# Attention of a gated cross-attention block with queries in natural layout: scores in 64x64 array tiles, values packed on GpSimd and multiplied in 128x64 array tiles

## The chip, the cores and the metric

The kernel runs on the 8 cores of one Trainium2 chip. Each core takes 8 of the 64 sequences of the batch and a full copy of the weights, and no core waits for another. The metric is the device time of the slowest core, in microseconds (us). A core has TensorE (PE, with PEld for its weight loads), VectorE (DVE), ScalarE (ACT), GpSimd (POOL), and SyncE (SP), which here issues every DMA.

## What is computed

```python
x = x + tanh(g_xattn) * attention(layernorm(x), ctx, ctx)   # 64 sequences of 64 tokens, D = 256
x = x + tanh(g_ffn)   * ffn(layernorm(x))

# attention: 16 heads of 16, causal, softmax(q k^T / 4) v; queries are the normed x itself,
#            keys and values are the context itself (no projections)
# ffn:  probs = softmax(x @ w_router); the 4 largest of 16, renormalised -> combine
#       moe  = sum over experts e of combine[:, e] * (silu(x @ w_gate[e]) * (x @ w_up[e])) @ w_down[e]   # width 128
#       shared = (silu(x @ w_sh_gate) * (x @ w_sh_up)) @ w_sh_down                                       # width 704
#       out  = moe + sigmoid(x @ w_sh_expert_gate) * shared
```

All arrays are float32.

## The kernel before

A core's 8 sequences are 4 **pairs** (0 to 3) of 128 tokens. Pairs 0 and 1 are group 0, pairs 2 and 3 group 1. Each pair goes through attention and routing, and each group then through 22 **chunks** of the feed-forward part (16 experts and 6 pieces of the shared one).

Attention of a pair takes these steps. DVE norms x and writes it into `x_norm` with zeros between the two sequences (`center1`, L668, two instructions of 64 rows). PE transposes that in four pieces (L868), ACT copies them to `q_t` (L541). PE makes the scores in four float32 matmuls of 128x128 by 256 columns (`score`, L882) against `k_block`, which the host has laid out with zeros, so that one matmul serves four heads of both sequences. The first two matmuls fill the bank of heads 0 to 7 ("half 0"), the others that of half 1, and each half has its own semaphore. DVE masks each half and takes row maxima (`mask`, L682 and L686), POOL subtracts them (`shift`, L474), ACT takes the exponential (L548), PE transposes (`turn`, L898), ACT copies the result back into `k_block` (L555), and PE multiplies with the values (`value`, L907, eight matmuls of 66 columns: two heads of two sequences and two columns of ones, whose products are the softmax sums). DVE takes the reciprocal and scales (`scale`, L696 and L701, one L701 for each sequence). Residual, second norm, transposes (`project`, L916) and the router (`route`, L925) follow.

The feed-forward weights come in 22 DMAs (`raw`, four buffers; "weight 7" is the eighth). ACT rounds each to `w_hi` (L589), and the remainders are taken by DVE or, for weights 6, 15 and 18, by POOL (`wgu_lo`, L326) and by POOL (`wd_lo`, L505). A buffer is loaded again only when both remainders of its last content are made. Every feed-forward product is then three matmuls (L858 to L860).

Each engine runs its instructions in the order of the table `STEPS` and its companions: every step has a time by which the program sorts it, so the order is fixed when the kernel is built. In SP's queue the keys of pair 2 (`load_keys`, L340) wait for the last value product of pair 0, and the keys of pair 3 for that of pair 1. The values of pairs 2 and 3 (`load_values`, L346) go into the same two buffers. On ACT, the exponential of pair 2, half 0, stands ahead of the copy of the spread router weights (`spread_copy`, L580) and of the tanh of chunk 1 (L602). The router weights of a group are also stored to memory and loaded back spread over all partitions (`spread`, L376), and POOL multiplies them into each chunk (`weigh`, L496).

`warm` (L998) issues matmuls on zeros whose results nobody reads.

## Time and profile before

| | us |
|---|---|
| median of 3 runs (155.74 to 162.01) | 156.09 |
| span of the profiled execution, slowest core (core 1) | 154.5 |
| median run above that span | 1.6 |
| spans of the 8 cores | 149.2 to 154.5 |
| PE, DVE, POOL, ACT busy on core 1 | 132.6, 116.5, 75.8, 64.9 |

The profile is of one execution, on its slowest core. Its span runs from the first to the last instruction; what the device time has beyond it lies around the program. Times in the rows are counted from the start of the span. A row of the timeline gives start, duration, engine, line, operation, output and inputs, and in brackets how long the engine stood idle ahead of it and what ended that idle time. Two of PE's records make one float32 matmul; a transpose is one record.

### The profile page before, as it was taken

What the parts mean: (1) busy time and instruction counts of PE and PEld (TensorE: products, weight loads), DVE (VectorE), ACT (ScalarE), POOL (GpSimd) and SP (SyncE); (2) the same over time, 40 slices, a digit from 0 to 9 for tenths busy, and PEclk for the clock granted to TensorE, in tenths of its full rate; (3) what the DMA queues carried; (4) which work ended last, traced back from release to release, by engine and by line L of the source; (5) the groups of instructions that cost most, each with busy time, mean ns of one, the idle gap of its engine ahead of it and who ended that gap; (6) DMA issues with size and microseconds to landing.
All of it is one profiled execution on the core that took longest, in us unless ns stands there. A gap on an engine that the chain in (4) does not pass through costs nothing.

```text
span 154.5 us, 2865 instructions; the slowest of 8 cores (149.2 to 154.5 us)
## 1 busy us (share of the span) xinstructions
PE 132.6 (86%) x991; PEld 123.1 (80%) x991; DVE 116.5 (75%) x300; ACT 64.9 (42%) x153; POOL 75.8 (49%) x100
## 2 busy tenths in 40 slices
PE   6651997599699999686799989499999999999992
PEld 2331786478699999585799889499999999999991
DVE  5637689969998959999998999964787556655572
ACT  3115491514269735635382562141433322333330
POOL 4508353456269258953489776341523444333420
PEclk9998799659999999999879999969999999999999
DMA  3789407328554657643427100006233400000002
GB/s 76 261 259 297 168 1 225 116 61 243 180 189 125 108 165 197 245 140 103 121 85 225 34 0 0 0 9 210 96 103 105 123 15 4 2 0 0 4 0 68
DMA packets 7186, 16.85 MB, mean 109 GB/s; under 512 B 1058, under 2 KB 2564, under 8 KB 7172
## 3 DMA queue, kind: packets, MB, share of 16 engines
q1 hardware_dynamic: 7172, 16.67, 36.0%
q8 instruction: 8, 0.13, 0.3%
q14 instruction: 6, 0.05, 0.1%
HBM read 16.11 MB, written 0.56 MB: 108 GB/s over the span
## 4 chain that ended last, share of the span: by engine, by line
PE 41%; DVE 28%; DMA 10%; issue 9%; POOL 5%; ACT 2%; SPq 2%; DVEq 0%; POOLq 0%; ACTq 0%
DMA raw<-in_weights 10%; PE ffn_ps L858 8%; PE ffn_ps L860 8%; PE ffn_ps L859 8%; DVE h_lo L806 5%; DVE wgu_lo L326 4%; DVE act L789 3%; PE att_ps L858 3%; PE att_ps L860 3%; PE att_ps L859 3%; PE att_ps L882 2%; POOL act L496 2%; PE ffn_ps L882 2%; DVE act L793 2%; DVE scores L682 2%
## 5 line engine op out<-in xcount | busy, mean ns | idle before, releaser
L858 PE MATMUL ffn_ps<-x2t_hi,w_hi 128*128 128x256 f32 x172 | 50.2, 292 | 0.0
L860 PE MATMUL ffn_ps<-x2t_hi,wgu_lo 128*128 128x256 f32 x172 | 49.0, 285 | 0.0
L859 PE MATMUL ffn_ps<-x2t_lo,w_hi 128*128 128x256 f32 x172 | 48.9, 284 | 0.0
L496 POOL TENSOR_TENSOR act<-act,spread 128x256 f32<-128x256 f32 x32 | 26.8, 839 | 36.2 <-DVE act L793 25.5
L858 PEld LDWEIGHTS ffn_ps<-x2t_hi,w_hi 128*128 128x128 f32 x172 | 33.6, 195 | 0.2
L859 PEld LDWEIGHTS ffn_ps<-x2t_lo,w_hi 128*128 128x128 f32 x172 | 33.3, 194 | 0.0
L860 PEld LDWEIGHTS ffn_ps<-x2t_hi,wgu_lo 128*128 128x128 f32 x172 | 33.3, 194 | 0.0
L789 DVE SCALAR_TENSOR_TENSOR act<-act,ffn_ps 128x256 f32<-128x256 f32 (+2 forms) x45 | 18.4, 410 | 14.9 <-ACT act L602 14.6
L614 ACT ACTIVATE h_hi<-act 128x256 fp32r<-128x256 f32 (+2 forms) x45 | 18.3, 408 | 25.2 <-POOL act L496 22.4
L602 ACT ACTIVATE act<-ffn_ps 128x256 f32<-128x256 f32 (+1 forms) x44 | 16.6, 377 | 27.1 <-PE ffn_ps L860 27.0
L806 DVE TENSOR_TENSOR h_lo<-act,h_hi 128x256 fp32r<-128x256 f32 (+2 forms) x45 | 24.2, 541 | 5.0 <-ACT h_hi L614 5.0
L589 ACT ACTIVATE w_hi<-raw 128x768 fp32r<-128x768 f32 x21 | 17.4, 840 | 13.2 <-DMA raw<-in_weights 13.2
L505 POOL TENSOR_TENSOR wd_lo<-raw,w_hi 128x256 fp32r<-128x256 f32 (+1 forms) x22 | 19.1, 883 | 5.3 <-ACT w_hi L589 5.3
L793 DVE TENSOR_TENSOR act<-act,ffn_ps 128x256 f32<-128x256 f32 (+2 forms) x45 | 18.6, 415 | 1.5
L326 DVE TENSOR_TENSOR wgu_lo<-raw,w_hi 128x512 fp32r<-128x512 f32 (+1 forms) x19 | 16.5, 875 | 2.2 <-ACT w_hi L589 2.1
L496 POOL TENSOR_TENSOR act<-act,spread_sh 128x256 f32<-128x256 f32 (+1 forms) x11 | 8.9, 805 | 13.0 <-DVE act L793 13.0
L858 PE MATMUL ffn_ps<-w_hi,h_hi 128*128 128x256 f32 (+1 forms) x44 | 13.2, 299 | 0.0
L859 PE MATMUL ffn_ps<-wd_lo,h_hi 128*128 128x256 f32 (+1 forms) x44 | 12.8, 290 | 0.0
L860 PE MATMUL ffn_ps<-w_hi,h_lo 128*128 128x256 f32 (+1 forms) x44 | 12.7, 288 | 0.0
L858 PE MATMUL att_ps<-w_hi,h_hi 128*128 128x256 f32 (+1 forms) x44 | 12.3, 281 | 0.0
L860 PE MATMUL att_ps<-w_hi,h_lo 128*128 128x256 f32 (+1 forms) x44 | 12.2, 277 | 0.0
L859 PE MATMUL att_ps<-wd_lo,h_hi 128*128 128x256 f32 (+1 forms) x44 | 12.2, 277 | 0.0
(111 smaller groups left out, 215.8 us busy)
## 6 DMA issues: line engine op xcount, KB each, us to landing
raw<-in_weights SPq DMA_DIRECT2D x21, 384.0 KB, 3.7
spread<-combine_rows SPq DMA_DIRECT2D x7, 512.0 KB, 4.5
k_block<-in_keys SPq DMA_DIRECT2D x4, 512.0 KB, 5.7
v_block<-in_values SPq DMA_DIRECT2D x4, 264.0 KB, 7.2
resid<-in_x SPq DMA_DIRECT2D x4, 128.0 KB, 5.4
out<-resid SPq DMA_DIRECT2D x4, 128.0 KB, 1.8
spread_sh<-combine_rows SPq DMA_DIRECT2D x2, 128.0 KB, 5.2
raw<-in_last_gate_up SPq DMA_DIRECT2D x1, 128.0 KB, 2.6
```

What stands on the lines that cost most here:

```text
L326: return engine.tensor_tensor(wgu_lo[:, i, 0:width], raw[:, i % STAGING, 0:width], wgu_hi[:, i, 0:width].bitcast(f32), ALU.subtract)
L496: nc.gpsimd.tensor_tensor(act[0:rows, n % HIDDEN, :], act[0:rows, n % HIDDEN, :], weight, ALU.mult).then_inc(weighted, 1)
L505: nc.gpsimd.tensor_tensor(wd_lo[0:n, i, :], raw[0:n, slot, CHUNK_WIDTH:], wd_hi[0:n, i, :].bitcast(f32), ALU.subtract).then_inc(wd_lo_made, 1)
L589: nc.scalar.activation(w_hi[:, i, :], raw[:, slot, :], ACT.Copy).then_inc(w_hi_made, 1)
L602: nc.scalar.activation(act[0:rows, n % HIDDEN, :], gate_up_ps[n % DEPTH][0:rows, 0, :], ACT.Tanh, scale=0.5).then_inc(tanh_ready, 1)
L614: nc.scalar.activation(h_hi[0:rows, slot, where], act[0:rows, slot, where], ACT.Copy)\
L789: nc.vector.scalar_tensor_tensor(out=a[:, where], in0=a[:, where], scalar=1.0, in1=gate[:, where], op0=ALU.add, op1=ALU.mult).then_inc(gat ...
L793: nc.vector.tensor_tensor(a[:, where], a[:, where], up[:, where], ALU.mult).then_inc(upped, 1)
L806: nc.vector.tensor_tensor(h_lo[0:rows, slot, where], act[0:rows, slot, where], h_hi[0:rows, slot, where].bitcast(f32), ALU.subtract)\
L858: nc.tensor.matmul(out_ap, a_hi, b_hi, start=first, stop=False, skip_group_check=True)
L859: nc.tensor.matmul(out_ap, a_hi, b_lo, start=False, stop=False, skip_group_check=True)
L860: return nc.tensor.matmul(out_ap, a_lo, b_hi, start=False, stop=last, skip_group_check=True)
```

## The change

Queries stay in natural layout: one L668 of 128 rows writes `x_norm`, two transposes turn it, and ACT copies 256 columns. Keys are loaded by four DMAs of 64 partitions per pair (128 KB each), out of the same host array, so that a head's features stand on the partitions on which the transposed queries have them. The scores are eight matmuls of 64 rows by 64 columns by 256: tile row `half`, tile column `b` (the sequence). Values arrive in `v_raw`; a new POOL step `pack` copies their 512 columns of data, without the ones, into `v_block`, where DVE has written the columns of ones once. The value products are sixteen matmuls of 128 rows by 64 columns by 34, one for each head pair and sequence, and `scale` needs one L701 for both sequences. The host arrays are the same.

```diff
 VCOLS = 2 * 2 * HD + 2
+VTHIN = 2 * HD + 2
+SPAN = QUARTERS * SEQ
     "Pool": {
+        "pack": (-25.0, -19.0, -9.0, 4.0),
         "root1": (-29.5913, -29.0913, -17.1325, -12.4006),
         "shift0": (-21.36, -18.995, -5.0063, 15.9937),
...
-        x_norm = sb("x_norm", [128, 2, QUARTERS, 2, SEQ])
-        q_t = sb("q_t", [128, 2, QUARTERS, 128])
-        k_block = sb("k_block", [128, 2, QUARTERS, QUARTERS, SEQ])
+        x_norm = sb("x_norm", [128, 2, D])
+        q_t = sb("q_t", [128, 2, KC, PAIR])
+        k_block = sb("k_block", [128, 2, KC, 2, SPAN])
         scores = sb("scores", [128, HEADS, SEQ])
         row_max = sb("row_max", [128, HEADS])
         probs = sb("probs", [128, HEADS, SEQ])
-        v_block = sb("v_block", [128, 2, HEADS // 2, VCOLS])
+        v_raw = sb("v_raw", [128, 2, HEADS // 2, VCOLS])
+        v_block = sb("v_block", [128, 2, 2, HEADS // 2, VTHIN])
...
             def load_keys(p):
                 after(sp, valued[1], p - 1)
-                sp.dma_start(k_block[:, p % 2, :, :, :].rearrange("p c h k -> p (c h k)"), keys_in[p])\
-                    .then_inc(keys_loaded[p % 2], 16)
+                for q in range(2):
+                    for b in range(2):
+                        source = keys_in[p, b * SEQ:(b + 1) * SEQ, :].rearrange("i (k q n) -> i k q n", k=KC, q=2)
+                        sp.dma_start(k_block[q * SEQ:(q + 1) * SEQ, p % 2, :, b, :], source[:, :, q, :])\
+                            .then_inc(keys_loaded[p % 2], 16)
             def load_values(p):
-                after(sp, valued[1], p - 1)
-                sp.dma_start(v_block[:, p % 2, :, :].rearrange("p j v -> p (j v)"), values_in[p])\
+                after(sp, values_packed, p - 1)
+                sp.dma_start(v_raw[:, p % 2, :, :].rearrange("p j v -> p (j v)"), values_in[p])\
                     .then_inc(values_loaded[p % 2], 16)
...
+            def pack(p):
+                pool.wait_ge(values_loaded[p % 2], 16 * (p // 2 + 1))
+                after(pool, valued[1], p - 1)
+                nc.gpsimd.tensor_copy(
+                    v_block[:, p % 2, :, :, 0:2 * HD],
+                    v_raw[:, p % 2, :, 0:4 * HD].rearrange("p j (b d) -> p b j d", b=2)).then_inc(values_packed, 1)
...
-                if p == 0:
-                    ve.wait_ge(x_norm_zeroed, 1)
-                for b in range(2):
-                    rows = slice(b * SEQ, (b + 1) * SEQ)
-                    last = nc.vector.tensor_scalar(
-                        x_norm[rows, p % 2, :, b, :], resid[rows, p, :].rearrange("p (c n) -> p c n", c=QUARTERS),
-                        moments[rows, p, 0:1], rstd[rows, p:p + 1], ALU.subtract, ALU.mult)
-                last.then_inc(queries_normed, 1)
+                nc.vector.tensor_scalar(x_norm[:, p % 2, :], resid[:, p, :], moments[:, p, 0:1],
+                                        rstd[:, p:p + 1], ALU.subtract, ALU.mult).then_inc(queries_normed, 1)
...
-                for b in range(2):
-                    rows = slice(b * SEQ, (b + 1) * SEQ)
-                    last = nc.vector.tensor_tensor(
-                        attended[rows, half * 128:(half + 1) * 128]
-                        .rearrange("p (j h d) -> p j h d", j=4, h=2),
-                        pv[rows, :, 2 * HD * b:2 * HD * (b + 1)].rearrange("p j (h d) -> p j h d", h=2),
-                        inv_sum[rows, part].rearrange("p (j h) -> p j h", h=2)
-                        .unsqueeze(3).broadcast_to([SEQ, 4, 2, HD]), ALU.mult)
-                last.then_inc(scaled[half], 1)
+                nc.vector.tensor_tensor(
+                    attended[:, :].rearrange("p (k q j h d) -> p q k j h d", k=KC, q=2, j=2, h=2)[:, half],
+                    pv[:, :, 0:2 * HD].rearrange("p (k j) (h d) -> p k j h d", k=KC, h=2),
+                    inv_sum[:, part].rearrange("p (k j h) -> p k j h", k=KC, j=2)
+                    .unsqueeze(4).broadcast_to([128, KC, 2, 2, HD]), ALU.mult).then_inc(scaled[half], 1)
...
-            nc.vector.memset(x_norm[:, :, :, :, :], 0.0).then_inc(x_norm_zeroed, 1)
+            nc.vector.memset(v_block[:, :, :, :, 2 * HD:VTHIN], 0.0).then_inc(sums_zeroed, 1)
+            ve.wait_ge(sums_zeroed, 1)
+            for h in range(2):
+                nc.vector.memset(v_block[h * SEQ:(h + 1) * SEQ, :, :, :, 2 * HD + h:2 * HD + h + 1], 1.0)\
+                    .then_inc(sums_filled, 1)
...
-                for c in range(QUARTERS):
+                for c in range(KC):
                     last = nc.tensor.transpose(banks(p)["queries"][:, c * 128:(c + 1) * 128],
-                                               x_norm[:, p % 2, c, :, :].rearrange("p b n -> p (b n)"), ident[:, :])
+                                               x_norm[:, p % 2, c * 128:(c + 1) * 128], ident[:, :])
...
-                te.wait_ge(keys_loaded[p % 2], 16 * (p // 2 + 1))
-                for half in range(2):
-                    if before is not None:
+                te.wait_ge(keys_loaded[p % 2], 16 * 4 * (p // 2 + 1))
+                if before is not None:
+                    for half in range(2):
                         te.wait_ge(scaled[half], before + 1)
-                    for c in (2 * half, 2 * half + 1):
-                        last = nc.tensor.matmul(
-                            banks(p)["scores"][half][:, (c % 2) * 256:(c % 2 + 1) * 256], q_t[:, p % 2, c, :],
-                            k_block[:, p % 2, c, :, :].rearrange("p h k -> p (h k)"), start=True, stop=True)
-                    last.then_inc(scored[half], 1)
+                for k in range(KC):
+                    for b in range(2):
+                        for half in range(2):
+                            rows, tokens = slice(half * SEQ, (half + 1) * SEQ), slice(b * SEQ, (b + 1) * SEQ)
+                            last = nc.tensor.matmul(
+                                banks(p)["scores"][half][tokens, k * SPAN:(k + 1) * SPAN], q_t[rows, p % 2, k, tokens],
+                                k_block[rows, p % 2, k, b, :], start=True, stop=True, skip_group_check=True)
+                            if k == KC - 1 and b == 1:
+                                last.then_inc(scored[half], 1)
...
             def value(p, half):
-                te.wait_ge(values_loaded[p % 2], 16 * (p // 2 + 1))
+                te.wait_ge(values_packed, p + 1)
+                if p == 0:
+                    te.wait_ge(sums_filled, 2)
                 te.wait_ge(turned_copied[half], p + 1)
                 for j in range(4 * half, 4 * half + 4):
-                    last = nc.tensor.matmul(
-                        banks(p)["values"][half][:, (j % 4) * VCOLS:(j % 4 + 1) * VCOLS],
-                        p_t[:, p % 2, j, :], v_block[:, p % 2, j, :], start=True, stop=True)
+                    for b in range(2):
+                        tokens = slice(b * SEQ, (b + 1) * SEQ)
+                        last = nc.tensor.matmul(
+                            banks(p)["values"][half][tokens, (j % 4) * VTHIN:(j % 4 + 1) * VTHIN],
+                            p_t[:, p % 2, j, tokens], v_block[:, p % 2, b, head_pair(j), :], start=True, stop=True,
+                            skip_group_check=True)
                 last.then_inc(valued[half], 1)
```

POOL's queue gets the new step four times. This is the stretch from the second norm of pair 0 to the first `weigh`. Before:

```order
L466 TENSOR_TENSOR rstd<-rstd,minus_half 128x1 x2
L505 TENSOR_TENSOR wd_lo<-raw,w_hi 128x256 x3
L326 TENSOR_TENSOR wgu_lo<-raw,w_hi 128x512
L505 TENSOR_TENSOR wd_lo<-raw,w_hi 128x256
L474 TENSOR_TENSOR probs<-scores,row_max 128x512
L496 TENSOR_TENSOR act<-act,spread 128x256
```

and now:

```order
L489 TENSOR_TENSOR rstd<-rstd,minus_half 128x1 x2
L528 TENSOR_TENSOR wd_lo<-raw,w_hi 128x256 x2
L482 COPY v_block<-v_raw 128x16x32
L528 TENSOR_TENSOR wd_lo<-raw,w_hi 128x256
L337 TENSOR_TENSOR wgu_lo<-raw,w_hi 128x512
L528 TENSOR_TENSOR wd_lo<-raw,w_hi 128x256
L497 TENSOR_TENSOR probs<-scores,row_max 128x512
L519 TENSOR_TENSOR act<-act,spread 128x256
```

The copy of pair 2's values now stands between the remainders of weights 4 and 5, ahead of those of weight 6 and of the shift of pair 2, half 0; it waits for the values' DMA.

SP's queue, from the keys of pair 2 on. Before:

```order
L340 DMA k_block<-in_keys 128x1024
L356 DMA raw<-in_weights 128x768 x3
L340 DMA k_block<-in_keys 128x1024
L346 DMA v_block<-in_values 128x528
L356 DMA raw<-in_weights 128x768
```

and now:

```order
L355 DMA k_block<-in_keys 64x2x256 x4
L371 DMA raw<-in_weights 128x768 x3
L355 DMA k_block<-in_keys 64x2x256 x4
L361 DMA v_raw<-in_values 128x528
L371 DMA raw<-in_weights 128x768
```

The order of the loads is the same, with three more issues ahead of weight 5 and three more ahead of the values of pair 2.

## Rows read from the trace of the kernel before

**Rows 1.** Cores: span and mean granted clock of TensorE.

```profile
core 1: 154.5 us, clock 0.944
```

**Rows 2.** Windows, core 1: busy us (instructions) of PE, PEld, DVE, ACT, POOL; PE clock, DMA share, GB/s.

```profile
55.60:98.80 43.20, 36.13 (x284) 34.80 (x282) 40.04 (x98) 21.63 (x52) 30.84 (x36) 0.96 0.34 106
98.80:154.50 55.70, 52.59 (x433) 51.99 (x433) 33.25 (x85) 17.52 (x51) 18.56 (x24) 0.97 0.16 51
```

**Rows 3.** Timeline of PE: scores of pairs 0, 1, 2 and values of pair 0.

```profile
7.27 1.96 PE L882 MATMUL att_ps<-k_block,q_t 128*128 128x256 f32 x8 [0.76 <-DMA k_block<-in_keys]
14.72 3.48 PE L882 MATMUL ffn_ps<-k_block,q_t 128*128 128x256 f32 x8 [5.05 <-ACT q_t L541]
19.77 2.16 PE L907 MATMUL att_ps<-v_block,k_block 128*128 128x66 f32 x16
29.29 3.78 PE L882 MATMUL att_ps<-k_block,q_t 128*128 128x256 f32 x8
32.86 0.88 PE L925 MATMUL att_ps<-w_route,x2t 128*128 128x17 f32 x4
```

**Rows 4.** Windows of PE alone: length, busy us (instructions), granted clock, DMA share, GB/s.

```profile
28.00:34.80 6.80, 6.20 (x18) 0.50 0.33 94
```

**Rows 5.** Timeline of PE: the last chunk, whose matmuls have 64 rows.

```profile
111.50 0.28 PE L859 MATMUL ffn_ps<-x2t_lo,w_hi 128*128 128x256 f32 x1
111.61 0.28 PE L860 MATMUL ffn_ps<-x2t_hi,wgu_lo 128*128 128x256 f32 x1
111.82 0.38 PE L858 MATMUL ffn_ps<-w_hi,h_hi 64*128 64x256 f32 x1
112.04 0.28 PE L859 MATMUL ffn_ps<-wd_lo,h_hi 64*128 64x256 f32 x1
112.16 0.28 PE L860 MATMUL ffn_ps<-w_hi,h_lo 64*128 64x256 f32 x1
```

**Rows 6.** Groups by line and form, DVE: count, busy us, mean ns, idle before.

```profile
L701 DVE TENSOR_TENSOR attended<-att_ps,inv_sum 64x128 f32<-64x128 f32 x12 | 3.5, 289 | 0.3
L668 DVE TENSOR_SCALAR x_norm<-resid,moments,rstd 64x256 f32<-64x256 f32 x8 | 3.3, 411 | 1.4 <-POOL rstd L466 1.4
L725 DVE TENSOR_SCALAR x_norm<-resid,moments,rstd 128x256 f32<-128x256 f32 x4 | 1.9, 475 | 0.0
```

**Rows 7.** Timeline of ACT around weight 5 and the exponential of pair 2.

```profile
27.91 0.84 ACT L589 ACTIVATE w_hi<-raw 128x768 fp32r<-128x768 f32 x1 [3.74 <-DMA raw<-in_weights]
41.57 0.63 ACT L548 ACTIVATE probs<-probs 128x512 f32<-128x512 f32 x1 [2.28 <-POOL probs L474]
42.95 0.60 ACT L580 ACTIVATE spread<-att_ps 128x512 f32<-128x512 f32 x1 [0.74 <-PE att_ps L944]
43.60 0.36 ACT L602 ACTIVATE act<-ffn_ps 128x256 f32<-128x256 f32 x1
```

**Rows 8.** Timeline of SP: weights 5 to 7, values of pair 2.

```profile
22.39 10.52 SPq L356 DMA_DIRECT2D raw<-in_weights  x3
33.64 0.42 SPq L346 DMA_DIRECT2D v_block<-in_values  x1
```

**Rows 9.** Landing of the values of pair 2, counted from the issue in rows 8.

```profile
DMA to landing us min/median/max: 6.1/6.1/6.1
```

**Rows 10.** Timeline of POOL.

```profile
5.47 0.24 POOL L458 CAST causal<-causal_f 128x64 uint8<-128x64 f32 x1
30.54 2.59 POOL L505 TENSOR_TENSOR wd_lo<-raw,w_hi 128x256 fp32r<-128x256 f32 x3
35.90 1.29 POOL L326 TENSOR_TENSOR wgu_lo<-raw,w_hi 128x512 fp32r<-128x512 f32 x1 [2.77 <-ACT w_hi L589]
40.50 1.04 POOL L474 TENSOR_TENSOR probs<-scores,row_max 128x512 f32<-128x512 f32 x1 [2.16 <-DVE row_max L686]
55.64 0.73 POOL L496 TENSOR_TENSOR act<-act,spread 128x256 f32<-128x256 f32 x1 [4.66 <-DMA spread<-combine_rows]
```

**Rows 11.** Timeline of DVE: the gate of chunk 1.

```profile
44.31 0.41 DVE L789 SCALAR_TENSOR_TENSOR act<-act,ffn_ps 128x256 f32<-128x256 f32 x1
```

More of the change, by code:

```diff
@@ L212, in flamingo_block @@
         x2t = sb("x2t", [128, KC, PAIR])
-        p_t = k_block[:, :, :, :, :].rearrange("p s a b c -> p s (a b c)") \
-            .rearrange("p s (j t) -> p s j t", t=128)
+        p_t = k_block[:, :, :, :, :].rearrange("p s k b n -> p s (k b n)") \
+            .rearrange("p s (j t) -> p s j t", t=PAIR)
         logits = sb("logits", [128, EXPERTS + 8 - TOP_K])
@@ L248, in flamingo_block, with head_pair @@
                    [att_ps[:, 2 + p, 0:D] for p in range(GROUP_PAIRS)]]
+        def head_pair(j):
+            half, k, i = j // 4, j // 2 % 2, j % 2
+            return 4 * k + 2 * half + i
         def banks(pair):
@@ L255, in banks @@
             b = [(ffn_ps if pair == 1 else att_ps)[:, i, :] for i in order]
-            half = 4 * VCOLS
-            return {"queries": b[0], "scores": (b[2], b[3]),
+            half = 4 * VTHIN
+            return {"queries": b[0][:, 0:D], "scores": (b[2], b[3]),
                     "turned": (b[0], b[1]), "values": (b[2][:, 0:half], b[3][:, 0:half]),
@@ L275, in flamingo_block @@
         pool_step, tanh_made = sem("pool_step"), sem("tanh_made")
-        x_norm_zeroed, scores_filled = sem("x_norm_zeroed"), sem("scores_filled")
+        sums_zeroed, sums_filled, scores_filled = sem("sums_zeroed"), sem("sums_filled"), sem("scores_filled")
+        values_packed = sem("values_packed")
         zeros_made, half_made = sem("zeros_made"), sem("half_made")
@@ L520, in _ @@
                                     chunk_steps("weigh")[:TAIL], split_steps("Pool")):
+                if step == "pack":
+                    pack(n)
                 if step == "root1":
@@ L541, in query_copy @@
                 nc.scalar.activation(q_t[:, p % 2, :, :],
-                                     banks(p)["queries"].rearrange("p (c t) -> p c t", t=128),
+                                     banks(p)["queries"].rearrange("p (c t) -> p c t", c=KC),
                                      ACT.Copy).then_inc(query_copied, 1)
@@ L692, in scale @@
                 part = slice(8 * half, 8 * half + 8)
-                pv = banks(p)["values"][half].rearrange("p (j v) -> p j v", v=VCOLS)
+                pv = banks(p)["values"][half].rearrange("p (j v) -> p j v", v=VTHIN)
                 after(ve, x2_made, p)
@@ L696, in scale @@
                 nc.vector.reciprocal(inv_sum[:, part].rearrange("p (j h) -> p j h", h=2),
-                                     pv[:, :, 4 * HD:VCOLS]).then_inc(inv_made[half], 1)
+                                     pv[:, :, 2 * HD:VTHIN]).then_inc(inv_made[half], 1)
                 ve.wait_ge(inv_made[half], p + 1)
-                for b in range(2):
-                    rows = slice(b * SEQ, (b + 1) * SEQ)
-                    last = nc.vector.tensor_tensor(
-                        attended[rows, half * 128:(half + 1) * 128]
-                        .rearrange("p (j h d) -> p j h d", j=4, h=2),
-                        pv[rows, :, 2 * HD * b:2 * HD * (b + 1)].rearrange("p j (h d) -> p j h d", h=2),
-                        inv_sum[rows, part].rearrange("p (j h) -> p j h", h=2)
-                        .unsqueeze(3).broadcast_to([SEQ, 4, 2, HD]), ALU.mult)
-                last.then_inc(scaled[half], 1)
+                nc.vector.tensor_tensor(
[3 more added lines that the diff above has]
+                    .unsqueeze(4).broadcast_to([128, KC, 2, 2, HD]), ALU.mult).then_inc(scaled[half], 1)
             def residual(p):
```

## The prediction

> **What bounds the kernel now.** I read the cores first: core 1 is the slowest [rows 1] and carries the page. Then the windows of its trace, cut where the work changes [rows 2], and the timelines of the engines. Up to 35.9 us, attention of pairs 0 and 1 is a chain of waits: PE stands idle for 5.05 us ahead of the scores of pair 1 [rows 3], ACT for 3.74 us ahead of weight 5 [rows 7]. From 55.6 to 98.8 DVE is busy for 40.0 of 43.2 us and sets the pace. From 98.8 on PE is busy for 52.6 of 55.7 us; that is the feed-forward part of group 1, in which nothing is edited. Between 35.9 and 55.6 what one queue holds up decides, and only the timelines show that.
>
> Two places matter. In the first stage the scores of pairs 1 and 2 stand on the chain, and both run at the lower clock: 3.48 and 3.78 us against 1.96 us for pair 0 [rows 3], at a granted clock of 0.50, which is 1.2 GHz, from 28.0 to 34.8 us [rows 4]. The router of pair 0, which all later work needs, starts as the scores of pair 2 end (29.29 + 3.78 is 33.07; 32.86 in the row). In the second, ACT waits 2.28 us for POOL's shift of pair 2 before its exponential at 41.57 us, and behind that exponential stand the spread copy at 42.95 and the tanh of chunk 1 at 43.60 [rows 7].
>
> **The change, part by part.**
>
> *Scores.* Before, four matmuls, eight records, 0.245 us each at 2.4 GHz (1.96 / 8). Now eight matmuls, sixteen records, with as many columns. A tile of 64 rows makes a record no shorter: matmuls of 64 rows start 0.12 us apart, those of 128 rows 0.11 [rows 5]. So all depends on how many tiles run at once, and no row shows two. If four do, there are 4 slots, 0.98 us; if none do, 16 slots, 3.92 us. I take 9 slots, 2.2 us: records start in program order in every row, the two records of a product use the same tile and must follow each other, and only the next tile's first record can run beside the second. That is nearest to the 1.96 us of rows 3, so the scores cost what they did, and the ends go into the range. The Trainium skill, TensorEngine Tiling (Array Packing), Key Properties, says that tiles operate independently and that different tiles can load weights and multiply in parallel; by it the scores would take the 0.98 us, and the sum would be that of the first rival below. No run here shows it yet.
>
> *Changes of tile shape.* From 128 to 64 rows the next two starts are 0.21 and 0.22 us apart instead of 0.11 [rows 5], so 0.2 us a change, in and out 0.4 us. The chain passes the scores of pair 2: +0.4 us there.
>
> *Values.* 16 records in 2.16 us, 0.135 each [rows 3]. Twice as many, each with half the weight columns and half the moving columns: I take the same 2.16 us. Ends: 1.1 us (two tiles at once) and 4.3 us (no record shorter).
>
> *DVE.* The first norm takes one instruction for two: 2 x 0.411 becomes 0.475 at most (the same form on L725) [rows 6], 0.35 us less a pair. Scaling takes one L701 for two, 0.289 us less, twice a pair. Against that, half 0 of the scores is no longer ready halfway but at the end, so that DVE starts its masks up to 1.74 us later (half of 3.48). Pair 1's masks stand ahead of four scalings and one norm, which save 4 x 0.289 + 0.35, 1.5 us. In the first stage these cancel. In the DVE-bound stage two scalings of pair 3 are left: -0.6 us.
>
> *ACT.* The query copy has half the columns; behind it the scores wait. I count it at nothing: ACT stands waiting for weight 5 (3.74 us idle) just ahead of it [rows 7], and that landing, not the copy, starts the scores of pair 2.
>
> *SP.* Twelve more issues of 0.42 us [rows 8]. Six are ahead of weight 0, where the DMAs behind them wait for the bytes of the keys anyway; without that cover they would cost 2.5 us. Three are ahead of weight 5, +1.3 us on an issue that now follows the wait of the keys at once; its landing is bound by the 512 KB ahead of it, so 0 to +1.3, and I take 0. Three are ahead of the values of pair 2.
>
> *POOL.* Four copies of 512 elements. One-input work: 0.24 us for 64 elements; two-input work: 1.04 us for 512 [rows 10]. A copy costs between 0.6 and 1.3 us (the longest of 512, L326); I take 0.8 us. Those of pairs 0, 1 and 3 fall into waits: POOL's gaps, 4.66 us of idle time at 55.64 included. That of pair 2 does not. It waits for a DMA issued at 33.64 us that lands 6.1 us later, at 39.7 us [rows 8, 9], and behind it in POOL's queue stand work that was done long before (L505 of weight 5, inside 30.54 to 33.13; L326 of weight 6 at 35.90; its L505) and then the shift of pair 2. So the shift starts at 39.7 + 0.8 + 0.86 + 1.29 + 0.86, that is 43.5 us, where it started at 40.50 [rows 10]: 3.0 us later. With three more issues in front the landing may be up to 1.3 us later still, and if the weights and keys ahead of it leave sooner, 0.5 us earlier.
>
> *What of the 3.0 us arrives.* ACT's spread copy waited 0.74 us for PE after the exponential, and tanh of chunk 1 ended at 43.96, 0.35 us before DVE used it at 44.31 [rows 7, 11]. These 1.1 us are slack; 1.9 us go on, through the gate of chunk 1, DVE's remainder of weight 7, SP's queue, the store of the router weights and the load behind which POOL waits until 55.64 [rows 10]. The 0.4 us at the scores of pair 2 are inside them, since that path has the wait for POOL after it.
>
> **Sum.** 154.5 + 1.9 - 0.6 = 155.8 us of span, and the median run lies 1.6 us above the span of the profiled execution: **157.4 us**, 0.8% above 156.09. I put 2% (153.0 to 159.2) as what a measurement tells from no change. With the unknown costs of its terms (landing -0.5 to +1.3, copy -0.2 to +0.5, key loads in the first 15 us 0 to +1) this case alone spans 156.3 to 159.6 us. Chance 0.45.
>
> **Rivals.**
>
> *All four tiles at once* (0.25). A score block then takes half as long as before, 1.74 us at the lower clock instead of 3.48, less 0.4 us for the shapes. DVE's later start falls away and its 1.5 us saved remain, so the remainder of weight 3, on which SP's weight 7 and then the values of pair 2 wait, is 1.6 us earlier, and so is the landing, at 38.1 us. The shift is 1.4 us late, of which 0.3 passes the slack; -0.6 in the DVE stage; and weights 9 and 10 are loaded ahead of the crowd in which the spread load waited 4.66 us, which gives 0 to 1.5 us. 154.5 + 0.3 - 0.6 - 0.7 + 1.6 = 155.1, from 154.0 to 156.2. For it: the halves go to different banks, the tiles share no rows and columns within a turn of four. Against it: the two records of each product.
>
> *All four at once, and the copy waits for nothing* (0.12). If the values land before POOL arrives, the first stage's gain comes through: the scores of pair 2 are 1.9 us shorter less 0.4, weight 5 is 0.7 us earlier as the last value product of pair 0 is, so -2.2 at the router, -0.6 later, -0.2 for the query copy: 154.5 - 3.0 + 1.6 = 153.1. Against it: 39.7 us is far from the 32 us at which POOL gets there.
>
> *Tiles take turns, and PE holds the router back* (0.18, slower). Sixteen full slots: the scores of pair 2 need 7.6 us at the lower clock, less what the clock gives back from 34.8 us on. From 29.3 us on some 11.6 records fit before 34.8 (0.47 us each, 3.78 / 8), and the other 4.4 take 0.245: the block ends at 35.9 us against 33.07, +2.8, and +0.4 for the shapes. Router, choice and combination of pairs 0 and 1 stand behind that, and the spread copy with them: +3.2 - 0.6 and 1.6 around the span give 158.7. Pair 1's block is longer too and can start pair 2's up to 1.6 us later (half as much), which gives 160.3; I take 159.2. It decides in place of the wait for POOL as soon as a score block of pair 2 takes over 1.9 us longer than before. Against it: the tiles are separate by rows and columns.
>
> **Numbers.** Range 153.8 to 159.8 us: it leaves out most of the second rival and the tails. Faster by over 2%: 0.14 (the second rival, and the lower end of the first). Slower by over 2%: 0.21 (half of the third, and the upper end of the forecast). Within 2%: 0.65.
>
> **What would show it.** POOL's copy of pair 2 with a long wait for the values' DMA, 3 to 7 us, and the shift of pair 2 behind it at 42.5 us or later; ACT idle ahead of its exponential for more than 2.28 us. A block of scores at the full clock in 2.0 to 2.7 us. L701 at about 0.29 us and half as often. The forecast is wrong if the score block takes near 1 or near 4 us, if the values land before 36 us, or if the key loads of 64 partitions make the scores of pair 1 start a microsecond or more after 14.72 us.

## The result and the profile after

| kernel | median, us | ratio to before | 95% interval |
|---|---|---|---|
| before | 156.22 | 1 | |
| changed | 160.13 | 1.0257 | 1.0216 to 1.0299 |

The change makes the kernel 2.6% slower, 3.9 us. The forecast was 157.4, with a range that ended at 159.8. Executions in the chip's slower state are left out of all ratios here, while medians take in every run; the profiled executions of a, i and n below are such ones, and in that of the kernel before one die's cores are 1.7% behind the other's (153.2 against 150.6 us).

The profiled execution took 160.39 us, its slowest core 158.4 us of it. First its windows (columns as in [rows 2]), cut at the same events as there: the spread router weights reach POOL at 59.8 us, and pair 3 is combined by 102.9.

```profile
core 6: 158.4 us, clock 0.903
...
35.90:59.80 23.90, 20.27 (x165) 18.41 (x165) 17.36 (x56) 12.56 (x29) 11.70 (x13) 0.87 0.60 165
59.80:102.90 43.10, 37.09 (x325) 35.25 (x324) 41.22 (x101) 21.60 (x53) 30.90 (x36) 0.96 0.38 108
102.90:158.40 55.50, 52.59 (x433) 51.99 (x433) 32.87 (x86) 17.45 (x51) 18.57 (x24) 0.97 0.16 51
```

The DVE-bound stage takes 43.1 us (43.2 before) and the last one 55.5 (55.7 before) [rows 2]. So the loss is complete at 59.8 us, which was 55.6 before: 4.2 us, made in attention (in the middle of the cores the spread weights come at 58.5 instead of 54.0). The timeline of SP shows its first half (start, duration, queue, line, operation, tiles, count of issues in a run):

```profile
1.72 5.16 SPq L355 DMA_DIRECT2D k_block<-in_keys  x8
...
7.56 0.43 SPq L371 DMA_DIRECT2D raw<-in_weights  x1
...
23.59 3.25 SPq L355 DMA_DIRECT2D k_block<-in_keys  x4
26.94 8.18 SPq L371 DMA_DIRECT2D raw<-in_weights  x3
35.17 2.49 SPq L355 DMA_DIRECT2D k_block<-in_keys  x4
37.70 0.59 SPq L361 DMA_DIRECT2D v_raw<-in_values  x1
...
51.66 0.32 SPq L381 DMA_DIRECT2D combine_rows<-combine_t  x1
```

The same issues, and the store of the router weights, in the kernel before:

```profile
1.71 0.89 SPq L340 DMA_DIRECT2D k_block<-in_keys  x2
...
3.12 0.43 SPq L356 DMA_DIRECT2D raw<-in_weights  x1
...
21.96 0.33 SPq L340 DMA_DIRECT2D k_block<-in_keys  x1
...
46.19 0.42 SPq L366 DMA_DIRECT2D combine_rows<-combine_t  x1
```

Eight key issues take 5.16 us (two took 0.89), four take 3.25 (one took 0.33). Weight 0 is issued at 7.56 instead of 3.12 us, weight 5 at 26.94 instead of 22.39 and the values of pair 2 at 37.70 instead of 33.64 [rows 8]. The timelines of PE and ACT show what follows (idle time ahead of a row, and what ended it, in brackets):

```profile
7.76 1.72 PE L905 MATMUL att_ps<-k_block,q_t 64*64 64x256 f32 x16 [1.93 <-DMA k_block<-in_keys]
16.85 1.99 PE L905 MATMUL ffn_ps<-k_block,q_t 64*64 64x256 f32 x16 [6.75 <-ACT q_t L566]
22.05 0.66 PE L935 MATMUL att_ps<-v_block,k_block 128*64 128x34 f32 x16
32.89 1.99 PE L905 MATMUL att_ps<-k_block,q_t 64*64 64x256 f32 x16 [4.41 <-ACT q_t L566]
34.81 1.03 PE L954 MATMUL att_ps<-w_route,x2t 128*128 128x17 f32 x4
...
62.25 1.09 PE L905 MATMUL att_ps<-k_block,q_t 64*64 64x256 f32 x16
63.27 0.39 PE L877 MATMUL ffn_ps<-x2t_hi,w_hi 128*128 128x256 f32 x1
```

```profile
13.00 0.84 ACT L614 ACTIVATE w_hi<-raw 128x768 fp32r<-128x768 f32 x1 [7.18 <-DMA raw<-in_weights]
...
31.73 0.84 ACT L614 ACTIVATE w_hi<-raw 128x768 fp32r<-128x768 f32 x1 [5.50 <-DMA raw<-in_weights]
...
48.11 0.63 ACT L573 ACTIVATE probs<-probs 128x512 f32<-128x512 f32 x1 [7.13 <-POOL probs L497]
```

Weight 0 in the kernel before:

```profile
11.17 0.84 ACT L589 ACTIVATE w_hi<-raw 128x768 fp32r<-128x768 f32 x1 [4.46 <-DMA raw<-in_weights]
```

The scores have become short: 1.99 us at the lower clock where they took 3.48 and 3.78 [rows 3], 1.09 us at the higher one (pair 3). But those of pair 1 start 2.1 us later than at 14.72 and those of pair 2 3.6 us later than at 29.29, since ACT waits for weights (weight 0 at 13.00 us, before 11.17; weight 5 at 31.73, before 27.91 [rows 7]). The router of pair 0 is 2.0 us late. The second half of the loss is in POOL:

```profile
29.97 1.40 POOL L528 TENSOR_TENSOR wd_lo<-raw,w_hi 128x256 fp32r<-128x256 f32 x2
43.85 0.61 POOL L482 COPY v_block<-v_raw 128x512 f32<-128x512 f32 x1 [12.48 <-DMA v_raw<-in_values]
44.42 0.74 POOL L528 TENSOR_TENSOR wd_lo<-raw,w_hi 128x256 fp32r<-128x256 f32 x1
45.12 1.27 POOL L337 TENSOR_TENSOR wgu_lo<-raw,w_hi 128x512 fp32r<-128x512 f32 x1
46.35 0.72 POOL L528 TENSOR_TENSOR wd_lo<-raw,w_hi 128x256 fp32r<-128x256 f32 x1
47.03 1.04 POOL L497 TENSOR_TENSOR probs<-scores,row_max 128x512 f32<-128x512 f32 x1
...
59.85 0.74 POOL L519 TENSOR_TENSOR act<-act,spread 128x256 f32<-128x256 f32 x1 [2.48 <-DMA spread<-combine_rows]
```

POOL stands 12.48 us ahead of the copy of pair 2, then does what had queued up, and the shift comes at 47.03 instead of 40.50 [rows 10]. The store of the router weights follows at 51.66 (46.19 before).

### The profile page after: what moved, and what is told of

It is laid out like the page before. It is cut to its first block, busy times and chain, and to the rows that moved or that the text cites. A ratio compares the mean times of both kernels' runs of the same rounds, so it can differ in the third digit from the quotient of the medians.

```text
span 158.4 us, 3050 instructions; the slowest of 8 cores (154.2 to 158.4 us)
## 1 busy us (share of the span) xinstructions
PE 130.2 (82%) x1079; PEld 116.9 (74%) x1079; DVE 109.5 (69%) x290; ACT 64.0 (40%) x153; POOL 77.3 (49%) x104
## 4 chain that ended last, share of the span: by engine, by line
PE 39%; DVE 24%; issue 12%; DMA 10%; POOL 6%; SPq 5%; ACT 2%; DVEq 0%; POOLq 0%; ACTq 0%
PE ffn_ps L877 9%; PE ffn_ps L878 8%; PE ffn_ps L879 8%; DVE wgu_lo L337 5%; DMA raw<-in_weights 5%; DVE h_lo L821 4%; PE att_ps L877 3%; PE att_ps L879 3%; PE att_ps L878 3%; SPq L355 3%; DMA spread<-combine_rows 3%; DVE act L804 2%; DMA combine_rows<-combine_t 2%; POOL wd_lo L528 2%; POOL rstd L489 2%
## 5 line engine op out<-in xcount | busy, mean ns | idle before, releaser
L519 POOL TENSOR_TENSOR act<-act,spread 128x256 f32<-128x256 f32 x32 | 26.2, 819 | 32.8 <-DVE act L808 24.2
L821 DVE TENSOR_TENSOR h_lo<-act,h_hi 128x256 fp32r<-128x256 f32 (+2 forms) x45 | 24.8, 556 | 3.9 <-ACT h_hi L639 3.7
L627 ACT ACTIVATE act<-ffn_ps 128x256 f32<-128x256 f32 (+1 forms) x44 | 16.5, 376 | 25.4 <-PE ffn_ps L879 25.4
L528 POOL TENSOR_TENSOR wd_lo<-raw,w_hi 128x256 fp32r<-128x256 f32 (+1 forms) x22 | 18.3, 843 | 8.0 <-ACT w_hi L614 8.0
L337 DVE TENSOR_TENSOR wgu_lo<-raw,w_hi 128x512 fp32r<-128x512 f32 (+1 forms) x19 | 15.3, 808 | 3.9 <-ACT w_hi L614 3.9
```

Source lines behind the costliest of these rows:

```text
L337: return engine.tensor_tensor(wgu_lo[:, i, 0:width], raw[:, i % STAGING, 0:width], wgu_hi[:, i, 0:width].bitcast(f32), ALU.subtract)
L519: nc.gpsimd.tensor_tensor(act[0:rows, n % HIDDEN, :], act[0:rows, n % HIDDEN, :], weight, ALU.mult).then_inc(weighted, 1)
L528: nc.gpsimd.tensor_tensor(wd_lo[0:n, i, :], raw[0:n, slot, CHUNK_WIDTH:], wd_hi[0:n, i, :].bitcast(f32), ALU.subtract).then_inc(wd_lo_made, 1)
L627: nc.scalar.activation(act[0:rows, n % HIDDEN, :], gate_up_ps[n % DEPTH][0:rows, 0, :], ACT.Tanh, scale=0.5).then_inc(tanh_ready, 1)
L821: nc.vector.tensor_tensor(h_lo[0:rows, slot, where], act[0:rows, slot, where], h_hi[0:rows, slot, where].bitcast(f32), ALU.subtract)\
```

## Experiments

The kernels, with the start of four events as medians over the eight cores of one profiled execution each (none for a):

| kernel | ratio (95% interval) | scores 1 | weight 5 on ACT | router 0 | shift 2 |
|---|---|---|---|---|---|
| before | 1 | 14.4 | 26.5 | 32.2 | 39.7 |
| changed | 1.0257 (1.0216 to 1.0299) | 16.7 | 31.3 | 34.4 | 45.9 |
| a: one key DMA a pair | 0.987 (0.9723 to 1.0017) | | | | |
| b: copy of pair 2 later | 1.0149 (1.0064 to 1.0234) | 16.6 | 30.8 | 33.8 | 41.6 |
| c: a and b | 0.991 (0.9868 to 0.9952) | 14.5 | 26.5 | 29.0 | 36.9 |
| d: before, four key DMAs | 1.027 (1.017 to 1.037) | 17.0 | 31.5 | 36.4 | 44.1 |
| e: four DMAs of 2 KB pieces | 1.016 (1.0096 to 1.0224) | 16.1 | 30.9 | 34.0 | 44.6 |
| k: e, but one DMA for pairs 0, 1 | 1.0061 (1.0029 to 1.0092) | 14.3 | 28.3 | 31.3 | 42.2 |
| m: k and b | 0.9979 (0.9928 to 1.0029) | 14.3 | 29.3 | 32.4 | 40.1 |
| f: a, values packed by the host | 0.9836 (0.9792 to 0.9879) | 14.3 | 26.0 | 28.3 | 36.4 |

In the first row cores 0 to 3 and cores 4 to 7 lie up to 1.7 us apart (weight 5 at 27.1 and 25.4, shift 2 at 40.0 and 38.7), so a difference of a microsecond to that row says little.

### Undo the extra key DMAs (a, n), the place of the copy (b), both (c)

```diff
 def load_keys(p):
-    for q in range(2):
-        for b in range(2):
-            sp.dma_start(k_block[q * SEQ:(q + 1) * SEQ, p % 2, :, b, :], source[:, :, q, :])
+    sp.dma_start(k_block[:, p % 2, :, :, :].rearrange("p k b n -> p (k b n)"), keys_in[p])   # a, c
 # host: the keys as (half, feature) x (k, sequence, columns)
-        "pack": (-25.0, -19.0, -9.0, 4.0),
+        "pack": (-25.0, -19.0, 3.5, 4.0),                                                     # b, c
```

> The changed kernel, but the host lays the keys out so that one DMA of 128 partitions brings a pair's keys to the same places: two key issues ahead of weight 0 instead of eight, one ahead of weight 5 and of the values instead of four. Theory 1 (the key issues on SP hold back the first stage, and the copy of pair 2's values on POOL then holds back the shift): weight 0 is rounded near 11 us instead of 13.0, scores of pair 1 start near 14.5 instead of 16.85, the values of pair 2 are issued near 33 and land near 39.5, the shift of pair 2 comes near 43 instead of 47.0; time 155 to 157 us. Rival (the lower clock that the shorter scores leave behind is what costs): the issues were covered, the time stays within 1 us of 160.1.

> The changed kernel, but POOL's copy of pair 2's values stands behind the shift of pair 2, half 0, and the first weighing of chunk 0, instead of ahead of them; the eight and four key issues stay. Theory 1: the shift of pair 2 no longer waits 12.5 us in POOL's queue and comes near 43 us (the first stage stays 3 us late: 40 in the kernel before, plus 3); scores of pair 1 still start near 16.8; time 157 to 158.5 us. Rival (POOL's wait is hidden, all of the loss is the late first stage): no change, 159.5 to 160.5.

> Both edits: one key DMA a pair, and the copy of pair 2 behind the shift. Theory 1: nothing is left of the loss, and the scores at half their former time show: router of pair 0 near 30 to 31 us (32.4 in the middle of the cores before), shift of pair 2 near 37 to 38; time 152 to 154.5 us, below the kernel before. Rival (clock): 158 or more, with the clock of the cores as low as in the changed kernel, 0.91.

Measured: a 155.48 us, b 158.58, c 154.44. Theory 1 holds for a and c, and b lies 0.1 us above its range (its interval and that of the changed kernel overlap by 0.0018). The rival of the clock falls with a and c: the loss is gone with the extra DMAs. c is faster than before, by 0.9%, and its router of pair 0 comes at 29.0 us, a little ahead of what was expected. Its rows on SP and POOL, on its slowest core:

```profile
1.72 0.89 SPq L352 DMA_DIRECT2D k_block<-in_keys  x2
...
21.50 0.33 SPq L352 DMA_DIRECT2D k_block<-in_keys  x1
```

```profile
37.46 1.04 POOL L494 TENSOR_TENSOR probs<-scores,row_max 128x512 f32<-128x512 f32 x1 [2.16 <-DVE row_max L702]
41.11 0.74 POOL L516 TENSOR_TENSOR act<-act,spread 128x256 f32<-128x256 f32 x1 [2.61 <-ACT spread L602]
42.48 1.83 POOL L479 COPY v_block<-v_raw 128x512 f32<-128x512 f32 x2
...
53.91 0.74 POOL L516 TENSOR_TENSOR act<-act,spread 128x256 f32<-128x256 f32 x1 [3.82 <-DMA spread<-combine_rows]
```

The shift waits for DVE's row maxima again, as before the change, and stands at 37.46 instead of 40.50 us; the spread weights arrive at 53.91 instead of 55.64 [rows 10].

Kernel a was timed a second time:

> The kernel with one key DMA a pair and the copy where the change has it, timed again beside the other one, since its first interval was wide (0.9723 to 1.0017). Theory 1: 155.5 within 0.7, which is 1 us above the kernel with the copy behind the shift (154.44). Rival (the place of the copy is of no matter once the keys cost one issue): 154.4.

Its median was 154.89 us, beside 156.73 for the kernel before in the same call, and no ratio is given for it. That is the lower edge of theory 1 (154.8), but the kernel before took longer in this call too, and the ratio of the two medians, 0.988, would make it 154.4, the rival. So with one key DMA a pair the place of the copy is worth at most about 1 us and is not told from nothing. In the changed kernel, where the values land later, it was worth 1.1% (changed to b, with the overlap named above).

### The key DMAs alone, in the kernel before (d)

```diff
-    sp.dma_start(k_block[:, p % 2, :, :, :].rearrange("p c h k -> p (c h k)"), keys_in[p])
+    for b in range(2):       # 64 partitions
+        for q in range(2):   # every second block of 256 columns
+            sp.dma_start(blocks[:, :, q, :], source[:, :, q, :])
```

> The kernel before, with the keys of each pair loaded by four DMAs of 64 partitions and the same pieces of 1 KB as in the changed kernel, to their old places; nothing else is changed. Theory 1: SP's issues alone move weight 0 from about 11 to 13 us, and the router of pair 0 from 32.4 to 35 or 36; time 158 to 160 us. Rival (the DMAs behind the keys wait for the bytes of the keys anyway, which the prediction took): within 1 us of 156.2.

Measured: 160.87 us, 2.7% above before (1.7 to 3.7), a little over the range of theory 1. The rival was the prediction's own step, and it falls. The spread router weights reach POOL at 58.7 us in the middle of the cores, as in the changed kernel (58.5; 54.0 before, 52.2 in c). Nothing on PE, DVE or POOL is edited in this kernel; its timeline of SP on the slowest core repeats the changed one:

```profile
1.72 5.16 SPq L345 DMA_DIRECT2D k_block<-in_keys  x8
...
7.56 0.43 SPq L360 DMA_DIRECT2D raw<-in_weights  x1
...
25.73 2.48 SPq L345 DMA_DIRECT2D k_block<-in_keys  x4
```

The loads alone cost as much as the whole change. What the rest gains (c is 0.9% below before) the wait of the copy takes (about 1.1%).

### Number of issues or size of pieces, early or late (e, k, m), and another queue (i)

```diff
 # e: the host array of a; each DMA 64 partitions of one piece
+    for part in range(4):
+        rows, columns = slice(part // 2 * SEQ, (part // 2 + 1) * SEQ), part % 2
+        sp.dma_start(k_block[rows, p % 2, columns, :, :], keys_in[p, rows, columns * 512:(columns + 1) * 512])
 # k: as e for pairs 2 and 3, one DMA for pairs 0 and 1;  m: k and the "pack" of b
 # i: the changed kernel, the four DMAs of pair 1 issued in ACT's block, ahead of its first activation
+    sc.dma_start(k_block[q * SEQ:(q + 1) * SEQ, 1, :, b, :], source[:, :, q, :])
```

> The changed kernel with four key DMAs a pair as it has, but laid out by the host so that each brings 64 partitions of one piece of 2 KB instead of two of 1 KB. Theory 1a (the number of issues on SP costs, whatever is in them): an issue still takes 0.45 to 0.6 us, weight 0 is issued at 6 to 7.5 us, time 158.5 to 160. Theory 1b (the small pieces cost, in the issue and in the DMA engines): the issues fall to 0.42 us and the time to 156 to 157.5, half way to the 155.5 of one DMA a pair.

> The kernel with four key DMAs of 2 KB pieces a pair (158.33), but with one DMA for each of pairs 0 and 1; only pairs 2 and 3 have four. It parts the six issues ahead of weight 0 from the three ahead of weight 5 and the three ahead of the values of pair 2. Theory 1 with equal prices for the issues: scores of pair 1 start near 14.5, weight 5 is issued 1.3 to 2.5 us later than with one DMA, the time is 156.5 to 157.3. Rival a (only the early six cost): 155.5 within 0.5. Rival b (the early ones are caught up by the wait for the keys of pair 2): 158 or more.

> One key DMA for each of pairs 0 and 1, four of 2 KB pieces for pairs 2 and 3, and POOL's copy of pair 2 behind the shift. With the copy ahead of the shift the late issues cost some 1.5 us (157.25 against 155.48). If they cost by way of weight 5 and the router (first stage), the price stays: 155.6 to 156.2 (154.44 + 1.2 to 1.8). If they cost by way of the landing of the values for which POOL waits, it falls away here: 154.4 to 154.9.

Measured: e 158.33, k 157.25, m 156.25 us (with 156.73 for before in m's call; by its ratio 155.9). e stays just below theory 1a and above 1b. Its eight issues take nearly as long as with small pieces, and the engines move fewer packets (SP of e, then the page's DMA line of the changed kernel and of e):

```profile
1.72 5.01 SPq L354 DMA_DIRECT2D k_block<-in_keys  x8
```

```profile
DMA packets 8915, 16.86 MB, mean 106 GB/s; under 512 B 1250, under 2 KB 4804, under 8 KB 8900
```

```profile
DMA packets 7891, 16.86 MB, mean 108 GB/s; under 512 B 1250, under 2 KB 2756, under 8 KB 7876
```

So 1.0% goes with the pieces (changed to e, though the intervals overlap by 0.0008), and an issue of 64 partitions takes 0.63 us in the mean of the eight with pieces of 2 KB and 0.65 with 1 KB. From e to k, six early DMAs fewer: 1.0%, the intervals just apart; k comes out as theory 1 has it, and both rivals fall. From k to m, the place of the copy while the values land late: 0.8% (the intervals touch). From m to c, six late DMAs fewer without the wait on POOL: 0.7% (intervals overlap). m keeps the price, as expected if it is paid by way of weight 5 (28.3 and 29.3 us in the table against 26.5 in c); that a part is also paid by way of the values rests on the 0.8% alone. Together 3.5%, from 1.026 to 0.991.

The steps from e to c take away more than issues: one DMA of 128 partitions with pieces of 4 KB stands for four of 64 with 2 KB. They price a DMA of 64 partitions as a whole, SP's time and the transfer together.

> The changed kernel, with the four key DMAs of pair 1 issued by ACT at its start (it has nothing else to do before 5 us) instead of by SP; bytes, pieces and number of DMAs are the same, and the four issues of pairs 2 and 3 stay on SP. Theory 1 (SP's queue is what holds back the weights, each issue 0.6 us): weight 0 is issued near 5.1 us instead of 7.56 and rounded 1 to 2 us earlier, scores of pair 1 start near 15.3 instead of 16.85, time 158 to 159.2. Rival (the DMA engines are held up by the small pieces, whoever issues them): weight 0 is issued earlier and lands when it did, time 159.7 or more.

Measured: 159.35 us, ratio 1.0176 (1.013 to 1.0222), between the two expectations by time, and neither mechanism alone (its interval and that of the changed kernel overlap by 0.0006). Its slowest core:

```profile
4.91 0.43 SPq L371 DMA_DIRECT2D raw<-in_weights  x1
```

```profile
12.11 1.98 PE L909 MATMUL att_ps<-k_block,q_t 64*64 64x256 f32 x16 [5.54 <-DMA k_block<-in_keys]
15.66 1.96 PE L909 MATMUL ffn_ps<-k_block,q_t 64*64 64x256 f32 x13 [0.95 <-ACT q_t L565]
```

Weight 0 goes out 2.65 us earlier and the scores of pair 1 start 1.2 us earlier; but the keys of pair 0 now share the DMA engines with those of pair 1 and arrive later: their scores start at 12.11 us instead of 7.76, in the middle of the cores at 11.3 instead of 8.1. The Trainium skill, DMA: Bandwidth & Descriptors, Rules for kernel authors, says that spreading DMAs over issuing engines brings no bandwidth and saves only issue time, because they interleave on the same engines. This trace agrees: 2.65 us of issue time saved, 3.2 us lost in the landing of the first pair (middle of the cores). The same section advises one transfer of 128 partitions in place of two of halves, which a against the changed kernel bears out.

Weight 0 shows that SP's queue is not all. In i it goes out 2.65 us earlier but takes 7.9 us to land instead of 5.4, so on the slowest cores it lands at 12.8 us where it landed at 13.0 (it is rounded 0.8 us earlier in the middle of the cores). For this weight the rival has the mechanism. The windows from 4 to 12 us, before and changed (columns as in [rows 2]), show the DMA engines:

```profile
4.00:12.00 8.00, 4.22 (x21) 2.62 (x19) 3.81 (x9) 1.43 (x2) 2.12 (x8) 1.00 0.86 268
```

```profile
4.00:12.00 8.00, 4.17 (x26) 1.59 (x23) 2.90 (x7) 0.38 (x1) 1.96 (x8) 0.76 0.98 195
```

They were at least as busy after the change, but moved 195 GB/s instead of 268 (176 to 198 over the cores, 235 to 313 before; 191 to 228 in e, 174 to 247 in i). So the key loads of 64 partitions cost in SP's queue and in the transfer as well; how the 2.7% of d divide between the two no run here tells.

### The copy, the clock, the order of the tiles (f, g, l, h)

```diff
 # f: a, and the host lays the values out; pack, v_raw and the fills of the ones are gone
+    sp.dma_start(v_block[:, p % 2, :, :, :].rearrange("p b j v -> p (b j v)"), values_in[p])
 # g: c, l: f, each with
-        "turn0": (3, 2), "project": (0, 5)}
+        "turn0": (3, 2), "project": (4, 3)}   # matmuls on zeros after the projections of pairs 0 and 1
 # h: c with the loops of the scores as half, sequence, k instead of k, sequence, half
```

> One key DMA a pair, and no copy on POOL at all: the host lays the values out as the copy would, with the columns of ones, and the DMA writes them where PE reads them (272 KB instead of 264 KB; the fills of the ones on DVE fall away too). Theory 1 (the copies cost 0.6 us each but only the wait of the one for pair 2 was on the path): the same as the kernel with one key DMA and the copy moved behind the shift, 154.4, within 0.7 us. Rival (the copies hold POOL up elsewhere too, or the port they share with DVE): below 153.5.

Measured: 153.66 us, ratio 0.9836: the fastest here, ahead of both kernels, and at the edge between the two expectations; its interval and that of c overlap by 0.0011. A trace row speaks for a small cost of the copies: in c two of them (42.48, 1.83 us, above) stand ahead of the weighing of chunk 1 at 44.28 us.

> One key DMA a pair and the copy of pair 2 behind the shift, and of the matmuls on zeros four more after the projection of pair 0 (ahead of the scores of pair 2) and three instead of five after that of pair 1 (ahead of its router). In the kernel without this edit the scores of pair 2 ran at the lower clock on five of eight cores (1.98 instead of 1.09 us) and the five matmuls took 2.34 us ahead of the router of pair 1. Theory 2 (the lower clock around the router is what now eats a part of the gain): scores of pair 2 in 1.1 us on most cores, router of pair 1 about 1 us earlier, time 153 to 153.8. Rival (a weight DMA or the spread of the router weights decides behind it): 154.4 within 0.5 us.

> The kernel in which the host lays out the values and one DMA brings a pair's keys (153.66), with the matmuls on zeros moved to before the scores of pair 2 (four) and three instead of five ahead of the router of pair 1, which gave 0.4 us, not told from nothing, where the copy was on POOL. If the lower clock around the router is worth something: 152.8 to 153.4. If not: 153.7 within 0.4.

Measured: g 154.00 us (0.9876, 0.9839 to 0.9913), l 153.84 us (0.9869, 0.9825 to 0.9913). In c, where the edit was to help, the scores of pair 2 took 1.98 us on two cores, 1.29 to 1.55 on four and 1.09 on two, so there was less to gain than the five cores of the expectation. The edit does to the clock what it should, as in l on its slowest core:

```profile
25.52 0.81 PE L1004 MATMUL att_ps<-zeros 128*128 128x512 bf16 x3
27.96 1.09 PE L884 MATMUL att_ps<-k_block,q_t 64*64 64x256 f32 x16 [1.64 <-ACT q_t L550]
```

```profile
53.74 0.73 POOL L505 TENSOR_TENSOR act<-act,spread 128x256 f32<-128x256 f32 x1 [5.93 <-DMA spread<-combine_rows]
```

The scores of pair 2 take 1.09 us on seven of eight cores in g and in l, but the time stays that of c and of f. In g the first gate matmul starts 1.0 us earlier in the middle of the cores (32.2 against 33.2) and the shift of pair 2 only 0.2 us (36.7 against 36.9), since that waits for DVE; and in l POOL waits 5.93 us for the spread weights, whose store and load set the next start. Theory 2 falls.

> One key DMA a pair and the copy of pair 2 behind the shift, with the eight score matmuls written tile after tile (half, sequence, then the two of one tile) instead of in turns over the four tiles. Theory 3 (matmuls of one tile follow each other, others run beside them; the order of writing decides how many are under way): a block of scores at the full clock takes 2 us or more instead of 1.09, and the time is 0.5 to 1 us longer. Rival (each tile takes its work out of a queue, so the order is of no matter): 1.1 us as now.

Measured: 154.66 us, ratio 0.9906 (0.9854 to 0.9957), the same as c. Scores of pair 2 at the higher clock, in turns over the tiles (c, core 5) and tile after tile (h, its slowest core):

```profile
27.85 1.09 PE L902 MATMUL att_ps<-k_block,q_t 64*64 64x256 f32 x16 [0.67 <-ACT q_t L563]
```

```profile
28.44 1.12 PE L902 MATMUL att_ps<-k_block,q_t 64*64 64x256 f32 x16 [1.51 <-ACT q_t L563]
```

Theory 3 falls: the order of writing is worth 0.03 us.

## Why the prediction missed

**The step that failed** is "SP": six issues ahead of weight 0 were counted at nothing, since "the DMAs behind them wait for the bytes of the keys anyway", and the three ahead of weight 5 as well. Three things were wrong in it. An issue was priced at 0.42 us, the row of a DMA of 128 partitions; one of 64 took 0.62 (2.49 / 4) to 0.65 (5.16 / 8), and 0.81 in the mean of the four at 23.59, of which one took 1.36. The bytes of the keys were taken to move as before; from 4 to 12 us the DMA engines moved 195 GB/s instead of 268, no less busy. And the cover was not looked for in the trace: the scores of pair 0, which wait for the first keys, start at 8.1 us in the middle of the cores after and at 7.9 before, so the first keys land as they did, while weight 0 is issued 4.4 us later and rounded 1.8 us later (13.00 against 11.17). Some 2.6 us of 4.4 were covered, the rest not. Kernel d prices the whole term at 2.7%, and without the extra DMAs nothing of the loss is left (a, 0.987, at most 1.0017). The prediction had named the sign: scores of pair 1 a microsecond or more after 14.72 us; they start at 16.85.

**Scores.** 9 slots, 2.2 us, were forecast; 1.09 us was measured at the higher clock, and from the first score to the next product 1.02 us (62.25 to 63.27), 4 slots of 0.245. That is the first rival's count, all four tiles at once. The Trainium skill, TensorEngine Tiling (Array Packing), Key Properties, says that different tiles can load weights and multiply in parallel. This trace agrees, with 16 records in 1.09 us. The order of the records, which the prediction argued from, is of no matter either (h). This miss went the other way and hid a part of the first.

**Changes of shape.** 0.2 us each: the scores of pair 3 start 0.21 us after the product ahead of them, which starts at 62.04 us, as forecast.

**Values.** 2.16 us were forecast for a pair's two halves; 0.66 us a half, 1.32 together. Off the deciding path. The lower end, 1.1 us (two tiles at once), was the nearer one.

**DVE.** The groups by line and form (count, busy us, mean ns, idle before) give the forms of [rows 6] at the forecast price, half as often:

```profile
L718 DVE TENSOR_TENSOR attended<-att_ps,inv_sum 128x128 f32<-128x128 f32 x6 | 1.7, 292 | 0.2
L689 DVE TENSOR_SCALAR x_norm<-resid,moments,rstd 128x256 f32<-128x256 f32 x4 | 1.6, 411 | 1.4 <-POOL rstd L489 1.4
```

The DVE-bound stage was forecast 0.6 us shorter; it is 0.1 us shorter. From the spread weights in POOL to pair 3's combination it lasts 42.9 us in the middle of the cores before and after. On the slowest cores DVE is busy for 41.2 us of it instead of 40.0 [rows 2]: a chunk's work more falls into the stage (15 rows of L821 where 14 of its counterpart stood, one gate and one product more, 1.5 us together), and three halves are scaled in it instead of two. But cores 2 and 3, which have no more chunk work in it than before, take 42.9 and 42.8 us too. The saving does not arrive, and what sets the length of the stage instead stays open.

**POOL.** The mechanism was right in kind: the copy of pair 2 waits for the values, and the same three pieces of work stand between it and the shift. The copy took 0.61 us (0.8 forecast). The landing was taken as 39.7 us and came at 43.8, because the issue was 4.06 us late: the failed step again. The chain from there was forecast at 3.8 us (39.7 to 43.5) and took 3.2 (43.85 to 47.03).

**What arrives.** Shift 6.5 us late; 1.1 us of slack were forecast, and the store of the router weights is 5.5 us late, so the slack was right. Not in the forecast, though the first rival names it: from the store to the weighing 8.2 us pass instead of 9.4 (POOL waits 2.48 us for the load instead of 4.66), so that 4.2 arrive. What made that load quicker was not tried; 0.9 us of it are in the load's own flight (4.5 us instead of 5.4).

**Sum.** The prediction put 154.5 + 1.9 - 0.6. Measured are 154.5 + 4.2 - 0.1 - 0.2 = 158.4 us of span, and 2.0 us around it in the profiled execution: 160.4. Two terms were mis-sized in opposite directions: without the extra issues (a, 155.5 us) the kernel is 1.9 us below the forecast, which fits the gain of the scores that it had put at nothing, and with them 2.7 above. The ends of the unknown terms in the prediction, added to 157.4, make 156.7 and 160.2 and not the 156.3 and 159.6 that it states; 160.2 would have taken the measured time in, with at most 1 us for the early key loads. The third rival's 159.2 us lies nearest to the measured time by luck: its score block of 7.6 us took 1.99.

## What to carry to other kernels

Where a load is cut into more DMAs, price each issue and follow what is behind it in the issuing queue, and do not take the same bytes for the same transfer; "covered by the bytes" needs a row that shows when what stands behind them lands. A layout that forces the cut can often be made by whoever writes the source array, and one DMA of all partitions then keeps the gain of the small tiles (0.991 and 0.984 instead of 1.026). A copy that waits for a late transfer belongs behind the work that its engine could do meanwhile (about 1.1% here, and nothing that could be told where the transfer was in time).

## What the runs showed of the hardware

- An issue of a DMA of 64 partitions took 0.55 to 0.65 us on SP in the changed kernel (one of them 1.36), of 128 partitions mostly 0.33 to 0.45; but in the kernel before, the issues from 4.06 to 9.84 us, of 128 partitions too, took 0.53 to 1.19. The length of the pieces (1 or 2 KB) changed 5.16 us for eight to 5.01. The small issue of `gates` behind the eight took 0.59 us too, and 0.43 before.
- With the key loads in DMAs of 64 partitions the DMA engines were busy for 0.98 of the time from 4 to 12 us and moved 195 GB/s; with 128 partitions it was 0.86 and 268 (slowest cores).
- Four 64x64 tiles ran at once in float32: 16 records in 1.09 us at 2.4 GHz and 1.99 at 1.2 GHz, where 8 records of the whole array took 1.96 and 3.78. The order in which they are written did not matter (1.09 and 1.12).
- Sixteen records (eight products) in 128x64 tiles by 34 columns took 0.66 us, where eight records (four products) of the whole array by 66 columns took 1.00; each is half a pair.
- Issued from two queues, the keys of two pairs interleaved: the first pair's scores, which wait for them, started 3.2 us later.
